# Passage into the last stage of a four-layer network: earlier weight splits, table loads in pauses, a new order of the first units

## The chip, the cores and the metric

The kernel runs on one core of a Trainium2 chip. The metric is the device time of one execution in microseconds (us). The engines of the core work side by side, each through its own list of instructions, and wait for each other by semaphores: TensorE (PE) multiplies, VectorE (DVE) and ScalarE (ACT) work on vectors and read TensorE's results from PSUM, GpSimd (POOL) works in SBUF, SyncE (SP) issues transfers.

## The reference

Four layers in turn on an input of 2 x 512 x 256, each added to its input and followed by a layer norm: an attention with ALiBi, a mixture of 8 experts, a gated linear attention, and last a block with an attention of its own (16 heads of 128) and a mixture of experts. The change lies where the attention of this last block passes to its experts:

```python
ao = jnp.einsum('bhqk,bkhd->bqhd', attn, v).reshape(b, s, H * HD) @ wo
x = x + ao
h = rmsnorm(x, ln2_w)
t = h.reshape(-1, d)
logits = t @ gate_w.T
probs = jax.nn.softmax(logits, axis=-1)
topv, topi = jax.lax.top_k(probs, K)          # K = 6 of E = 16
topv = topv / jnp.sum(topv, axis=-1, keepdims=True)
cw = jnp.zeros((T, E), t.dtype).at[jnp.arange(T)[:, None], topi].add(topv)
g = jnp.einsum('td,eid->eti', t, eg_w)        # I = 176
u = jnp.einsum('td,eid->eti', t, eu_w)
hh = jax.nn.silu(g) * u
routed = jnp.einsum('eti,edi,te->td', hh, ed_w, cw)
shared = jax.nn.silu(t @ sg_w.T) * (t @ su_w.T) @ sd_w.T
out = x + (routed + shared).reshape(b, s, d)
```

## The kernel before

Every product of this block is made of three matmuls: an fp32 operand is split into a high part (a rounded copy) and a low part (the operand minus the high part), and high by high, high by low and low by high are summed.

**Stage D, the attention.** 32 heads (16 of each of the 2 batches) of 4 query tiles each are 128 steps N. At a step TensorE transposes the exponentials (L1194), makes a part of the projections of the next heads and the scores of step N + 2 (L1185); VectorE takes the maxima (L1427), the reciprocal of the row sums (L1433) and the normalisation (L1436), and makes the low parts. `project_out(n)` (L1224) multiplies the output of head n by its rows of wo. GpSimd (`pool_d`) splits the raw weights of each pair of heads, one 128x256 part per step. After the steps VectorE and ScalarE make the second rmsnorm of batch 0: `act_root` takes the root, `dve_scale` scales four tiles (L1302, semaphore `hn_ready`), TensorE transposes them (L1263, `pe_e_tokens`), ScalarE makes XT_high (L1275), VectorE XT_low (L1280). The last `project_out` stands behind these transposes, and needs AOT_low (L1446), which VectorE makes after the scalings. Then VectorE adds the output of batch 1 (L1452, `accumulate`) and goes through the same for batch 1.

**Stage E, the experts.** The intermediate features are cut into 25 chunks of 128 (3 of the shared expert with the router's rows in chunk 0, 22 of the routed ones). A unit u is a chunk and a batch; units 0 to 2 are chunks 0 to 2 of batch 0, units 3 to 5 the same of batch 1, then the batches alternate. For each unit TensorE makes gate and up (`G`, L1578, 12 matmuls of 512 columns), ScalarE silu (`silu`, L1538), VectorE the hidden product (`hidden`, L1715, or L1720 and L1725 with the combine weights in between), ScalarE HT_high (`high_h`, L1544), VectorE HT_low (`low_h`, L1730), and TensorE the down product (`D`, L1590, 6 matmuls), which is summed in PSUM over all chunks. The order of TensorE is written out by hand in `ORDER`: "G0 G1 X D0 G2 ...", where X is the transposes of batch 1, L the transposes of the logits (L1598), C that of the combine weights (L1604); from unit 9 on it is G(u) D(u-2). The logits leave PSUM with a copy (L1680, `logits_out`), `shift_logits` subtracts their maxima, ScalarE takes exp (L1555), `route` (L1695 to L1706) picks the 6 largest and scales them, and after C a copy (L1748) goes to DRAM and from there, spread over partitions, to the buffers CWX (L1121).

GpSimd (`pool_e`) splits each chunk of weights with a cast (L1671) and a subtraction (L1673) of 128x768, into 4 slots. SyncE loads the raw chunks into 2 buffers, each after the split of the chunk two before (`load_chunk`). ScalarE holds one set of function tables at a time; sqrt, silu and exp each need a load (ACT_TABLE_LOAD), which stands ahead of the first activation that needs it. `load_table` is an activation of one column that is there for its table alone.

Of the kernel before, what the change touches and what calls it, by code (L numbers as in the profile page):

```python
# [75 lines left out]
def program(nc, io, out):  # L76
    with ExitStack() as ctx:  # L77
# [23 lines left out]
        rstd = sb("rstd", [P, TT])  # L101
        var = sb("var", [P, TT])
        eps5 = sb("eps5", [P, 1])
        table_use = sb("table_use", [P, 1])
        negmax = sb("negmax", [P, 8])
        rowsum = sb("rowsum", [P, 8])
        rinv = sb("rinv", [P, 8])
# [265 lines left out]

        def load_table(function):

            nc.scalar.activation(table_use[:, :], eps5[:, :], function)

        def act_sqrt(act, phase):

# [925 lines left out]
        def act_d(act):  # L1305
# [64 lines left out]
            aot_high(HEADS - 1)  # L1370
            act_x_high(act, 2, XT_HL, 0, 0)
            act_root(act, 2, 1)
            act_e(act)

        def pt_block(pt, N):
# [9 lines left out]
        def dve_d(dve, own, add):  # L1385
# [111 lines left out]
            accumulate(1, 0)  # L1497
            accumulate(1, 1)
            mean_squares(1)
            dve_scale(dve, own, R, 2, 1)  # L1500
            dve_e(dve, own)


# [1 line left out]
        UNITS += [(c, b) for c in range(SHARED_CHUNKS, CHUNKS) for b in range(B)]  # L1505
        SHIFTED, EXPONENTIALS, WEIGHTS, WEIGHTS_TURNED, WEIGHTS_OUT = range(1, 6)
        LAST = len(UNITS)
        ORDER = "G0 G1 X D0 G2 D1 G3 L D2 G4 G5 C G6 D3 G7 D4 G8 D5 D6".split()
        for u in range(9, LAST):
            ORDER += [f"G{u}", f"D{u - 2}"]  # L1510
        ORDER += [f"D{LAST - 2}", f"D{LAST - 1}"]
# [4 lines left out]
        def downs_of(done):  # L1516

            return max(DOWNS.index(u) for u in done) + 1
# [13 lines left out]
        def act_e(act):  # L1532
            def silu(u):
                act.wait_ge(sem("e_gate"), u + 1)
                if u in FIRST_OF_BATCH:
                    act.wait_ge(sem("e_lt"), FIRST_OF_BATCH.index(u) + 1)
                wait(act, sem("e_h"), u - 1)
                nc.scalar.activation(SG1[:, u % 2, :], PS[:, u % 2, :], ACT.Silu).then_inc(sem("e_silu"), 1)  # L1538

            def high_h(u):  # L1540
                act.wait_ge(sem("e_h"), u + 1)
                if u >= HT_RING:
                    act.wait_ge(sem("e_down"), downs_of([u - HT_RING]))
                nc.scalar.activation(HT_HL[0][:, u % HT_RING, :], HB1[:, u % 2, :], ACT.Copy)\  # L1544
                    .then_inc(sem("e_ht"), 1)

            for u in range(len(UNITS)):
                silu(u)
                if u > 0:
                    high_h(u - 1)  # L1550
                if u == 2:
                    act_x_high(act, 3, XT_HL, 1, 6)
                if u == 4:
                    act.wait_ge(sem("e_routing"), SHIFTED)
                    nc.scalar.activation(cw, lg1, ACT.Exp).then_inc(sem("e_routing"), 1)  # L1555
            high_h(len(UNITS) - 1)
            for b in range(B):
                act.wait_ge(sem("e_down"), len(UNITS) - 1 + b)
                nc.scalar.activation(YT1[:, b, :, :], PS[:, 4 + 2 * b:6 + 2 * b, :], ACT.Copy).then_inc(sem("e_y_out"), 1)
            act_sqrt(act, 4)  # L1560
# [71 lines left out]
        def pool_d(pool):  # L1632

            def split(m, part):
                at = PART_AT[part]
                half = slice(at, at + D)
                if part[0] == "o":
                    raw = RAW_O[:, at - QKV_WORDS:at - QKV_WORDS + D]
                    pool.wait_ge(sem("wo_in"), 16 * m + 16)
                    wait(pool, sem("d_wo"), 2 * m - 2)  # L1640
                else:
                    raw = RAW_QKV[m % 2][:, half]
                    pool.wait_ge(sem(f"wd_in{m % 2}"), 16 * (m // 2) + 16)
                    if m >= 2:
                        last = ("v", 2 * m - 3) if part[0] == "v" else (part[0], 2 * m - 4 + int(part[1]))
                        pool.wait_ge(sem("d_pieced"), PIECE[last] + 1)
                nc.gpsimd.tensor_copy(WP[m % 2][0][:, half], raw).then_inc(sem("d_w_high"), 1)  # L1647
                pool.wait_ge(sem("d_w_high"), PART[m, part] + 1)
                nc.gpsimd.tensor_tensor(WP[m % 2][1][:, half], raw, WP[m % 2][0][:, half].bitcast(F32), ALU.subtract)\  # L1649
                    .then_inc(sem("d_w_split"), 1)  # L1650

            for m, part in PARTS[0:6]:
                split(m, part)
            pool.wait_ge(sem("c_copied"), TT)
            for m, part in PARTS[6:12]:
                split(m, part)
            for N in range(QT * HEADS):
                pool.wait_ge(sem("d_rinv"), min(N + 2, QT * HEADS))
                if (N // QT, N % QT) in STEP_PART:
                    split(*PARTS[STEP_PART[N // QT, N % QT]])  # L1660
            pool_e(pool)

        def pool_e(pool):

            for c in range(CHUNKS):
                pool.wait_ge(sem(f"w1_in{c % 2}"), 16 * (c // 2) + 16)
                if c in (2, 3):
                    pool.wait_ge(sem("d_wo"), HEADS - 2)
                if c >= 4:
                    pool.wait_ge(sem("e_down"), downs_of(chunk_units(c - 4)))  # L1670
                nc.gpsimd.tensor_copy(W_HL[c % 4][0][:, :], W1R[c % 2]).then_inc(sem("e_w_high"), 1)  # L1671
                pool.wait_ge(sem("e_w_high"), c + 1)
                nc.gpsimd.tensor_tensor(W_HL[c % 4][1][:, :], W1R[c % 2], W_HL[c % 4][0][:, :].bitcast(F32),  # L1673
                                        ALU.subtract).then_inc(sem("e_w_split"), 1)

        def dve_e(dve, own):
            def logits_out(b):
                u = FIRST_OF_BATCH[b]
                dve.wait_ge(sem("e_gate"), u + 1)
                nc.vector.tensor_copy(LT1[:, b * S:(b + 1) * S], PS[0:E1, u % 2, :]).then_inc(sem("e_lt"), 1)  # L1680

            def shift_logits():
                dve.wait_ge(sem("e_logits"), B)
                own.step(nc.vector.tensor_copy(lg1, PS[:, 7, 0:TT * E1].rearrange("p (t e) -> p t e", e=E1)))
# [24 lines left out]
            def hidden(u):  # L1709
                c, b = UNITS[u]  # L1710
                if u < ROUTED:
                    dve.wait_ge(sem("e_silu"), u + 1)
                    dve.wait_ge(sem("e_up"), u + 1)
                    wait(dve, sem("e_ht"), u - 1)
                    nc.vector.tensor_tensor(HB1[:, u % 2, :], SG1[:, u % 2, :], PS[:, 2 + u % 2, :], ALU.mult)\  # L1715
                        .then_inc(sem("e_h"), 1)
                    return
# [4 lines left out]
                dve.wait_ge(sem("e_silu"), u + 1)  # L1722
                dve.wait_ge(sem("e_scaled"), u + 1 - ROUTED)
                wait(dve, sem("e_ht"), u - 1)
                nc.vector.tensor_tensor(HB1[:, u % 2, :], SG1[:, u % 2, :], UA1[:, u % 2, :], ALU.mult)\  # L1725
                    .then_inc(sem("e_h"), 1)

# [4 lines left out]
                    .then_inc(sem("e_ht_low"), 1)  # L1732

            for u in range(len(UNITS)):
                if u in FIRST_OF_BATCH:
                    logits_out(FIRST_OF_BATCH.index(u))
                hidden(u)
                if u > 0:
                    low_h(u - 1)
                if u == 2:  # L1740
                    dve_x_low(dve, 3, XT_HL, 1, 6)
                if u == 3:
                    shift_logits()
                if u == 4:
                    route()
                if u == 5:
                    dve.wait_ge(sem("e_routing"), WEIGHTS_TURNED)
                    nc.vector.tensor_copy(CWT, PS[:, 7, 0:P]).then_inc(sem("e_routing"), 1)  # L1748
                if u == 5:
# [599 lines left out]
```

## Time and profile before

| | us |
|---|---|
| median of 3 runs | 1049.23 |
| lowest and highest | 1047.59, 1050.88 |
| the profiled execution | 1045.45 |
| its span | 1043.6 |
| TensorE busy, share of the span | 961.6, 92% |
| VectorE busy | 618.4, 59% |
| ScalarE busy | 405.4, 39% |
| GpSimd busy | 299.6, 29% |

The span is the time from the first to the last instruction in the profile. A busy time is the sum over an engine's instructions; matmuls overlap in it, so the start of one to the start of the next (0.23 us at 512 columns) is what one costs TensorE, and the 0.39 us of a row is its whole passage.

### The profile page before, as it was taken

The numbers are of one execution on the slowest core, as the hardware profiler recorded it, in microseconds if no ns is written. First come the engines' busy times: TensorE is split into PE (matmuls) and PEld (weight loads), VectorE is DVE, ScalarE is ACT, GpSimd is POOL, SyncE is SP. The second block draws the span as 40 slices with busy tenths as digits, with TensorE's granted clock in tenths as the row PEclk, the third lists the DMA queues.
The fourth block names the chain that finished last, engine by engine and source line by source line (L and its number), as shares of the span: only waits on it lengthen the run. The fifth ranks groups of instructions, "written<-read, shape, count | busy, mean of one in ns | idle before, by whom it ended". The sixth has DMA issues, their size and how long they took to land. (4 is left out here: it accounts for less than half of the span.)

```text
span 1043.6 us, 15874 instructions
## 1 busy us (share of the span) xinstructions
PE 961.6 (92%) x5575; PEld 709.9 (68%) x5576; DVE 618.4 (59%) x1314; ACT 405.4 (39%) x850; POOL 299.6 (29%) x399
## 2 busy tenths in 40 slices
PE   9789899999759998799999999999997799999994
PEld 4445556666524555588888888888886678888883
DVE  4777171222154577777777778777776565454455
ACT  4256622121216133455455555454554232222222
POOL 4421002000050434144333433343314033433320
PEclk9999999999979999999999999999999899999998
DMA  7845551011131000111111111111011034333411
GB/s 220 256 127 183 206 182 51 20 46 41 49 135 46 1 2 31 37 45 42 41 42 41 41 61 62 42 41 41 12 41 41 20 106 130 106 106 120 122 46 41
DMA packets 40787, 78.90 MB, mean 76 GB/s; under 512 B 5976, under 2 KB 25576, under 8 KB 40648
## 3 DMA queue, kind: packets, MB, share of 16 engines
q1 hardware_dynamic: 35880, 67.98, 19.9%
q0 software_dynamic: 3024, 8.31, 2.5%
q10 hardware_dynamic: 1808, 1.62, 0.6%
q8 instruction: 45, 0.74, 0.3%
q14 instruction: 30, 0.25, 0.1%
HBM read 68.60 MB, written 9.24 MB: 75 GB/s over the span
## 5 line engine op out<-in xcount | busy, mean ns | idle before, releaser
L1647 POOL CAST WP_high<-A 128x256 fp32r<-128x256 f32 x128 | 53.0, 414 | 239.1 <-DVE rinv L1433 230.9
L1333 ACT ACTIVATE A<-PS,negmax 128x128 f32<-128x128 f32 (+3 forms) x128 | 67.6, 528 | 129.7 <-DVE negmax L1427 129.7
L1649 POOL TENSOR_TENSOR WP_low<-A,WP_high 128x256 fp32r<-128x256 f32 x128 | 98.6, 771 | 10.2
L1538 ACT ACTIVATE A<-PS 128x512 f32<-128x512 f32 x50 | 29.8, 598 | 143.3 <-PE PS L1578 143.3
L1720 DVE TENSOR_TENSOR A<-PS,A 128x512 f32<-128x512 f32 x44 | 30.4, 691 | 84.9 <-PE PS L1578 80.8
L1578 PE MATMUL PS<-XT_high,W_high 128*128 128x512 f32 x200 | 78.7, 394 | 0.0
L1578 PE MATMUL PS<-XT_high,W_low 128*128 128x512 f32 x200 | 78.5, 393 | 0.0
L1578 PE MATMUL PS<-XT_low,W_high 128*128 128x512 f32 x200 | 78.4, 392 | 0.0
L1436 DVE TENSOR_SCALAR A<-A,rinv 128x128 f32<-128x128 f32 (+3 forms) x128 | 74.8, 584 | 4.5
L1671 POOL CAST W_high<-A 128x768 fp32r<-128x768 f32 x25 | 29.9, 1196 | 139.7 <-PE PS L1590 126.9
L1194 PE MATMUL PS<-ident,A 128*128 128x128 f32 x320 | 59.0, 283 | 11.4 <-DVE A L1436 11.3
L1419 DVE SCALAR_TENSOR_TENSOR QK_low<-PS,QK_high 128x512 fp32r<-128x512 f32 x64 | 43.9, 686 | 35.1 <-ACT QK_high L1325 35.1
L2152 DVE TENSOR_REDUCE negmax<-PS 128x1 f32<-128x384 f32 (+3 forms) x88 | 53.5, 637 | 18.5 <-PE PS L1941 18.1
L1427 DVE TENSOR_REDUCE negmax<-PS 128x1 f32<-128x128 f32 (+3 forms) x128 | 61.4, 479 | 1.0 <-PE PS L1187 1.0
L1441 DVE TENSOR_TENSOR PT_low<-PS,PT_high 128x128 fp32r<-128x128 f32 (+3 forms) x128 | 61.2, 478 | 0.8 <-ACT PT_high L1340 0.8
L1172 PE MATMUL PS<-XTD_high,WP_high 128*128 128x512 f32 x128 | 55.9, 437 | 3.6 <-DVE QK_low L1419 1.8
L1340 ACT ACTIVATE PT_high<-PS 128x128 fp32r<-128x128 f32 (+3 forms) x128 | 55.0, 430 | 8.0 <-PE PS L1194 8.0
L1325 ACT ACTIVATE QK_high<-PS 128x512 fp32r<-128x512 f32 x64 | 38.2, 597 | 42.6 <-PE PS L1172 42.3
L488 PE MATMUL PS<-A 128*128 x120 | 54.2, 595 | 0.0
L662 DVE TENSOR_TENSOR A<-A,PS 128x512 f32<-128x512 f32 x23 | 15.8, 688 | 64.6 <-PE PS L488 64.6
L2100 ACT ACTIVATE A<-PS 128x1024 f32<-128x1024 f32 (+3 forms) x64 | 42.6, 706 | 25.7 <-PE PS L1970 23.0
L1433 DVE RECIPROCAL rinv<-rowsum 128x1 f32<-128x1 f32 x128 | 20.9, 164 | 52.1 <-ACT A L1333 47.8
(282 smaller groups left out, 2572.4 us busy)
## 6 DMA issues: line engine op xcount, KB each, us to landing
A<-in_w_qkv SPq DMA_DIRECT2D x16, 768.0 KB, 4.5
A<-in_w_chunks SPq DMA_DIRECT2D x25, 384.0 KB, 3.2
A<-in_L_w_gate_up SPq DMA_DIRECT2D x8, 1024.0 KB, 5.0
A<-in_L_w_down SPq DMA_DIRECT2D x8, 512.0 KB, 6.6
A<-in_w_o SPq DMA_DIRECT2D x16, 256.0 KB, 2.6
A<-cw_rows SPq DMA_DIRECT2D x8, 512.0 KB, 4.2
qk_parts<-A SPq DMA_DIRECT2D x8, 384.0 KB, 3.2
A<-qk_parts SPq DMA_DIRECT2D x18, 128.0 KB, 5.9
```

The costliest lines, as they stand in the source:

```text
L488: ins = nc.tensor.matmul(PS[:, 2 * g + p, :], XT[:, k, n * P:(n + 1) * P] if shared else XIT[:, p, k, :], A[:, bass.ds(at + (k * 2 + g) * ...
L1172: ins = nc.tensor.matmul(PS[:, bank, :], WP[m % 2][w][:, w_at:w_at + P], XTD_HL[x][:, k, b * S:(b + 1) * S], start=k == 0 and x + w == 0, ...
L1194: ins = nc.tensor.transpose(PS[:, 2 + N % 2, j * P:(j + 1) * P], PB1[:, N % 4, j * P:(j + 1) * P], ident[:, :])
L1333: nc.scalar.activation(PB1[:, N % 4, 0:w], PS[:, N % 2, 0:w], ACT.Exp, bias=negmax[:, N % 8:N % 8 + 1], accum_out=rowsum[:, N % 8:N % 8 + ...
L1340: nc.scalar.activation(pt_block(PT_HL[0], N), turned(N), ACT.Copy).then_inc(sem("d_pt_high"), 1)
L1427: nc.vector.tensor_reduce(negmax[:, N % 8:N % 8 + 1], PS[:, N % 2, 0:(N % QT + 1) * P], AX_X, ALU.max, negate=True).then_inc(sem("d_max"), 1)
L1436: nc.vector.tensor_scalar(PB1[:, N % 4, 0:w], PB1[:, N % 4, 0:w], rinv[:, N % 8:N % 8 + 1], None, ALU.mult).then_inc(sem("d_norm"), 1)
L1441: nc.vector.tensor_tensor(pt_block(PT_HL[1], N), turned(N), pt_block(PT_HL[0], N).bitcast(F32), ALU.subtract).then_inc(sem("d_pt_low"), 1)
L1578: ins = nc.tensor.matmul(PS[:, 2 * g + u % 2, :], W_HL[c % 4][w][:, at:at + P], XT_HL[x][:, k, b * S:(b + 1) * S], start=k == 0 and x + w ...
L1647: nc.gpsimd.tensor_copy(WP[m % 2][0][:, half], raw).then_inc(sem("d_w_high"), 1)
L1649: nc.gpsimd.tensor_tensor(WP[m % 2][1][:, half], raw, WP[m % 2][0][:, half].bitcast(F32), ALU.subtract)\
L2152: nc.vector.tensor_reduce(negmax0[:, b, at:at + (n - 1) * QT + 1:QT], PS[:, ring_bank(use), 0:n * w].rearrange("p (h k) -> p h k", h=n), AX_X,
```

## The change

- GpSimd: chunks 0 and 1 are split inside stage D, at the end of step N = 119, ahead of the last two parts of wo; chunks 2 and 3 wait for the four scaled tiles of batch 0 (`hn_ready`) besides what they waited for.
- ScalarE: silu's table is loaded by a `load_table` right after the second root; exp's after HT_high of unit 3 and silu's again after exp. For units 2, 3 and 4, `high_h(u - 1)` stands ahead of `silu(u)`, and exp stands ahead of `silu(4)`.
- VectorE: the copy of the logits of batch 0 stands ahead of the scalings of batch 1. For units 2, 3 and 4, `low_h(u - 1)` stands ahead of `hidden(u)`; `route` stands ahead of `low_h(3)` and `hidden(4)`; the copy after C stands behind `hidden(4)` instead of `low_h(4)`. `hidden(u)` waits for `low_h(u - 2)` too, as its input buffer is written again.
- TensorE: C stands between G4 and G5 instead of between G5 and G6.

```diff
@@ load_table
-            nc.scalar.activation(table_use[:, :], eps5[:, :], function)
+            at = [ACT.Sqrt, ACT.Silu, ACT.Exp].index(function)
+            nc.scalar.activation(table_use[:, at:at + 1], eps5[:, :], function)
@@ act_d
             act_root(act, 2, 1)
+            load_table(ACT.Silu)
             act_e(act)
@@ dve_d
             mean_squares(1)
+            logits_out(dve, 0)
             dve_scale(dve, own, R, 2, 1)
@@ ORDER
-        ORDER = "G0 G1 X D0 G2 D1 G3 L D2 G4 G5 C G6 D3 G7 D4 G8 D5 D6".split()
+        ORDER = "G0 G1 X D0 G2 D1 G3 L D2 G4 C G5 G6 D3 G7 D4 G8 D5 D6".split()
@@ act_e
             for u in range(len(UNITS)):
-                silu(u)
-                if u > 0:
+                if 2 <= u <= 4:
                     high_h(u - 1)
                 if u == 2:
                     act_x_high(act, 3, XT_HL, 1, 6)
                 if u == 4:
+                    load_table(ACT.Exp)
                     act.wait_ge(sem("e_routing"), SHIFTED)
                     nc.scalar.activation(cw, lg1, ACT.Exp).then_inc(sem("e_routing"), 1)
+                    load_table(ACT.Silu)
+                silu(u)
+                if u == 1 or u > 4:
+                    high_h(u - 1)
@@ pool_d
                     split(*PARTS[STEP_PART[N // QT, N % QT]])
+                if N == QT * (HEADS - 2) - 1:
+                    split_chunk(pool, 0)
+                    split_chunk(pool, 1)
             pool_e(pool)
+        def split_chunk(pool, c):
+            pool.wait_ge(sem(f"w1_in{c % 2}"), 16 * (c // 2) + 16)
+            if c in (2, 3):
+                pool.wait_ge(sem("d_wo"), HEADS - 2)
+                pool.wait_ge(sem("hn_ready"), TT + QT)
+            if c >= 4:
+                pool.wait_ge(sem("e_down"), downs_of(chunk_units(c - 4)))
...
@@ pool_e
-            for c in range(CHUNKS):
+            for c in range(2, CHUNKS):
+                split_chunk(pool, c)
@@ hidden, at both of its products
                 wait(dve, sem("e_ht"), u - 1)
+                wait(dve, sem("e_ht_low"), u - 1)
@@ dve_e
             for u in range(len(UNITS)):
-                if u in FIRST_OF_BATCH:
-                    logits_out(FIRST_OF_BATCH.index(u))
-                hidden(u)
-                if u > 0:
+                if u == FIRST_OF_BATCH[1]:
+                    logits_out(dve, 1)
+                if u == 4:
+                    route()
+                if 2 <= u <= 4:
                     low_h(u - 1)
                 if u == 2:
                     dve_x_low(dve, 3, XT_HL, 1, 6)
+                hidden(u)
+                if u == 1 or u > 4:
+                    low_h(u - 1)
                 if u == 3:
                     shift_logits()
                 if u == 4:
-                    route()
-                if u == 5:
                     dve.wait_ge(sem("e_routing"), WEIGHTS_TURNED)
                     nc.vector.tensor_copy(CWT, PS[:, 7, 0:P]).then_inc(sem("e_routing"), 1)
```

## Rows read from the trace of the kernel before

**Rows 1.** The chain that ended last: start, length, engine, instructions.
```profile
857.65 2.72 PE PS L1578 x12
```
**Rows 2.** Timeline of TensorE, 803 to 811 us: start, length, operation [idle before].
```profile
803.91 0.83 PE L1263 MATMUL PS<-ident,A 128*128 128x128 f32 x4
...
810.21 0.63 PE L1578 MATMUL PS<-XT_high,W_high 128*128 128x512 f32 x1
```
**Rows 3.** Timeline of TensorE, 816 to 844 us: X, D0, D1, D2, C.
```profile
816.37 1.04 PE L1263 MATMUL PS<-ident,A 128*128 128x128 f32 x8
821.02 0.50 PE L1590 MATMUL PS<-HT_high,W_high 128*128 128x512 f32 x1 [3.61 <-DVE HT_low L1730]
...
828.45 0.50 PE L1590 MATMUL PS<-HT_high,W_high 128*128 128x512 f32 x1 [1.44 <-DVE HT_low L1730]
...
834.27 0.50 PE L1590 MATMUL PS<-HT_high,W_high 128*128 128x512 f32 x1 [0.85 <-DVE HT_low L1730]
...
843.17 0.33 PE L1604 MATMUL PS<-ident,A 128*128 128x128 f32 x1 [1.80 <-DVE A L1706]
```
**Rows 4.** Stretches: busy time of each engine, then the granted clock of TensorE.
```profile
822.00:825.00 3.00, 3.00 (x8) 2.32 (x8) 0.00 (x0) 0.00 (x0) 0.00 (x0) 0.50 0.00 0
841.00:843.00 2.00, 0.37 (x2) 0.00 (x0) 1.90 (x21) 1.48 (x3) 0.00 (x0) 1.00 0.00 0
```
**Rows 5.** Timeline of GpSimd, 800 to 804 us.
```profile
800.82 0.83 POOL L1671 CAST W_high<-A 128x768 fp32r<-128x768 f32 x1
801.74 1.84 POOL L1673 TENSOR_TENSOR W_low<-A,W_high 128x768 fp32r<-128x768 f32 x1
```
**Rows 6.** Timeline of VectorE, 802 to 821 us; the first scaling alone, then merged.
```profile
802.13 1.73 DVE L1302 SCALAR_TENSOR_TENSOR A<-R,rms,biasrow 128x256 f32<-128x256 f32 x1
...
802.13 5.03 DVE L1302 SCALAR_TENSOR_TENSOR A<-R,rms,biasrow 128x256 f32<-128x256 f32 x4
...
808.75 1.22 DVE L1280 TENSOR_TENSOR XT_low<-PS,XT_high 128x1024 fp32r<-128x1024 f32 x1 [0.99 <-ACT XT_high L1275]
...
814.63 1.68 DVE L1302 SCALAR_TENSOR_TENSOR A<-R,rms,biasrow 128x256 f32<-128x256 f32 x4
816.22 0.67 DVE L1680 COPY A<-PS 16x512 f32<-16x512 f32 x1
818.89 1.28 DVE L1715 TENSOR_TENSOR A<-A,PS 128x512 f32<-128x512 f32 x2 [2.00 <-ACT A L1538]
```
**Rows 7.** Timeline of ScalarE, 807 to 840 us.
```profile
807.69 1.02 ACT L1275 ACTIVATE XT_high<-PS 128x1024 fp32r<-128x1024 f32 x1 [3.20 <-PE PS L1263]
...
838.46 1.28 ACT L1555 ACT_TABLE_LOAD   x1
839.75 0.31 ACT L1555 ACTIVATE A<-A 128x128 f32<-128x128 f32 x1
```
**Rows 8.** Timeline of VectorE, 840 to 851 us: route, the turned weights, hidden(6).
```profile
840.10 0.71 DVE L1695 MAX8 mx<-A 128x8 f32<-128x16 f32 x8
...
844.23 0.28 DVE L1748 COPY A<-PS 128x128 f32<-128x128 f32 x1
...
850.22 0.69 DVE L1720 TENSOR_TENSOR A<-PS,A 128x512 f32<-128x512 f32 x1 [3.50 <-DMA A<-cw_rows]
```
**Rows 9.** Timelines of VectorE and TensorE, steps 120 to 123.
```profile
779.83 0.16 DVE L1433 RECIPROCAL rinv<-rowsum 128x1 f32<-128x1 f32 x1
...
787.16 0.51 PE L1194 MATMUL PS<-ident,A 128*128 128x128 f32 x3
...
789.40 0.66 PE L1194 MATMUL PS<-ident,A 128*128 128x128 f32 x4 [1.37 <-DVE A L1436]
```
**Rows 10.** Timelines of VectorE, GpSimd and TensorE in the even beat, 943 to 946 us.
```profile
943.39 0.68 DVE L1730 TENSOR_TENSOR HT_low<-A,HT_high 128x512 fp32r<-128x512 f32 x1
...
943.46 1.30 POOL L1671 CAST W_high<-A 128x768 fp32r<-128x768 f32 x1 [4.93 <-PE PS L1590]
...
945.88 0.39 PE L1590 MATMUL PS<-HT_high,W_high 128*128 128x512 f32 x1
```

More of the change, by code:

```diff
@@ L103, in program @@
         eps5 = sb("eps5", [P, 1])
-        table_use = sb("table_use", [P, 1])
+        table_use = sb("table_use", [P, 3])
         negmax = sb("negmax", [P, 8])
@@ L1660, in pool_d, with logits_out @@
                     split(*PARTS[STEP_PART[N // QT, N % QT]])
+                if N == QT * (HEADS - 2) - 1:
+                    split_chunk(pool, 0)
+                    split_chunk(pool, 1)
             pool_e(pool)
-        def pool_e(pool):
-            for c in range(CHUNKS):
[L1666 to L1674, printed above, removed]
+        def split_chunk(pool, c):
[5 more added lines that the diff above has]
+                pool.wait_ge(sem("e_down"), downs_of(chunk_units(c - 4)))
+            nc.gpsimd.tensor_copy(W_HL[c % 4][0][:, :], W1R[c % 2]).then_inc(sem("e_w_high"), 1)
+            pool.wait_ge(sem("e_w_high"), c + 1)
+            nc.gpsimd.tensor_tensor(W_HL[c % 4][1][:, :], W1R[c % 2], W_HL[c % 4][0][:, :].bitcast(F32),
+                                    ALU.subtract).then_inc(sem("e_w_split"), 1)
+        def pool_e(pool):
+            for c in range(2, CHUNKS):
+                split_chunk(pool, c)
+        def logits_out(dve, b):
+            u = FIRST_OF_BATCH[b]
+            dve.wait_ge(sem("e_gate"), u + 1)
+            nc.vector.tensor_copy(LT1[:, b * S:(b + 1) * S], PS[0:E1, u % 2, :]).then_inc(sem("e_lt"), 1)
         def dve_e(dve, own):
[L1677 to L1680, printed above, removed]
             def shift_logits():
@@ L1724, in hidden @@
                 wait(dve, sem("e_ht"), u - 1)
+                wait(dve, sem("e_ht_low"), u - 1)
                 nc.vector.tensor_tensor(HB1[:, u % 2, :], SG1[:, u % 2, :], UA1[:, u % 2, :], ALU.mult)\
```

## The prediction

> **What bounds the kernel now.** I read the chain of work that ended last first. From 857 us to the end of the last gate-up group it is TensorE alone: a unit of the last stage is a gate-up group of 12 matmuls (2.72 us, [rows 1]) and a down group of 6, which takes half of that, 1.36 us. G9, the first gate-up group of the even beat, starts at 857.65 [rows 1], and the same piece comes every 4.08 us up to G49. 50 units cost 204 us, and no edit here removes a matmul. What can be gained is where TensorE stands still or runs at the lower clock between the last heads of the attention and the point where this beat is reached, that is ahead of G9. So I went on to the timeline of each engine from 780 to 862 us. TensorE begins the transposes of batch 0 at 803.91 and G0 only at 810.21 [rows 2], 6.3 us for some 2.5 us of work between them. Then it waits before D0, D1, D2 and the transpose of the combine weights (C) for 3.61, 1.44, 0.85 and 1.80 us [rows 3]. It also loses time to its clock: the granted clock was 0.50 (1.2 GHz) at 822 to 825 us, after the pause of 3.61 us, and 1.00 at 841 to 843 us, in the pause of 1.80 us [rows 4]. Below, an event "moves to" a time of the profiled execution (span 1043.6 us, device time 1045.45 us).
>
> **Part a, the splits.** GpSimd splits chunks 0 to 3 back to back, chunk 1 from 800.82 [rows 5]. The first of the four scalings of batch 0 (L1302) starts at 802.13 while a subtraction of GpSimd, 801.74 to 803.58 [rows 5], is running, and takes 1.73 us. The four together take 5.03 us; the same four for batch 1, with GpSimd idle, take 1.68 us [rows 6]. So a VectorE instruction with two SBUF operands waits here for the end of a running GpSimd instruction. XT_low, which reads PSUM and SBUF, took 1.22 us under the same neighbour [rows 6]; I take it as not delayed. The Trainium skill (SBUF — State Buffer, Who interferes with whom) says that VectorE and GpSimd share a port pair under an exclusive lock, held for the whole instruction, and that only VectorE's two-input or two-port instructions take part. The trace agrees: 803.86 is 0.28 us after GpSimd's end. That rule speaks against this change too, as the normalisation L1436 of the heads, to which two splits are moved, is of that kind; its price is worked out from rows below.
>
> After the change chunks 2 and 3 wait for the four scalings, which then end at 802.13 + 1.68 = 803.81. The next limit is TensorE, which begins the transposes at 803.91 anyway [rows 2]; eight take 1.04 us when nothing holds them [rows 3], to 804.95. XT_high (1.02 us, [rows 7]) ends at 806.05, XT_low (1.22) at 807.3; before it ended at 808.75 + 1.22 = 809.97. AOT_low no longer stands behind late scalings, so the last project_out runs from about 805.2 to 806.7, under cover of XT_high. Gain at XT_low: 2.67 us. G0, which began at 810.21, moves to 807.35. GpSimd's chunks 2 and 3 then run from 804.1 to about 809.7, ahead of the scalings of batch 1, and G2 needs chunk 2 only past 815, so they cost nothing; if they had to end before G1, the first half of this gain would be lost.
>
> **Part b, to D0.** Before, D0 begins 821.02 - 809.97 = 11.05 us after XT_low. The chain is accumulate, statistics, root, four scalings, copy of the logits (L1680, 0.67 us), table load for silu (1.28), silu, two hidden products, HT_low, D0 [rows 3, 6, 7]. Afterwards (1) accumulate need not wait 0.48 us for the slow project_out; (2) the copy of the logits goes ahead of the scalings and fills the 0.43 us in which VectorE waited for ScalarE's root: it delays them by 0.24 us; (3) the silu table loads right after the root, under the scalings, and both silus are done when they end. The scalings ended at 816.31, and D0 came 4.71 us later; now it comes after two hidden products (1.28 us, [rows 6]), one HT_low and the hand-over, about 2.0 us. Gain 0.48 - 0.24 + 2.71 = 2.95 us, so D0 moves to 807.3 + 8.1 = 815.4. The copy waits for G0's first half, ready near 808.9; VectorE gets there at 810.8, so this added wait is empty. What queues behind it are the scalings, hence X: the rows come at 812.2 to 813.4 and TensorE reaches X at 812.8, so X waits some 0.5 us, under D0's wait. The pause before D0 is then 815.4 - 813.7 = 1.7 us instead of 3.61.
>
> **Part c, D0 to D2.** From D0 to D1 took 828.45 - 821.02 = 7.43 us for 4.08 us of work [rows 3]: 1.44 is the wait for HT_low(1), which stood behind hidden(2) and so behind all of G2; 1.9 is mostly the clock of 822 to 825 us [rows 4]. With low_h(1) and high_h(1) ahead of unit 2, the wait goes. The clock is bounded by 0 and 1.9: a pause of 1.80 left it at 1.00, one of 3.61 brought it down; mine is 1.7 in one piece and stands nearer to the first, so I take 0. Gain 3.35 - 0.05 = 3.3. D1 to D2 took 5.82 us; the work in it (D1, G3, eight small transposes L) is 4.85. HT_low(2) now needs only the copy of the logits of batch 1, made at G3's half, and is ready when L ends. Gain 0.95. D2 moves to 824.3.
>
> **Part d, routing, and on to G9.** D2 to G9 took 857.65 - 834.27 = 23.4 us [rows 1, 3] for 20.4 of work; the difference is the wait of 1.80, C itself, a short wait for D6 and what each restart costs. Now C stands after G4. Route starts once exp is done: VectorE finishes the shift at 825.35, ScalarE's high_h(3) at 825.05; the exp table load and its reading (the load took 1.28 us, [rows 7], and the next instruction began 1.29 us after it) plus the 0.2 us dummy end at 826.5, half of it under the shift; exp ends at 826.8. Route took from 840.10 to just before C at 843.17, 3.0 us [rows 3, 8], so C comes at 829.95, while G4 ends at 828.4: the pause is 1.55 us, about as before. The silu table load (1.28 plus 0.2) lies under route. C to G9 then runs through: G5 to G8 and D3 to D6 are 16.3 us. Sum 1.36 + 2.72 + 1.55 + 16.3 and 0.45 for C and restarts = 22.4, gain 1.0 us. D3 waits for the copy of the turned weights (831.6), two units early. The combine weights landed 5.7 us after that copy (850.22 against 844.51, [rows 8]), so at 837.3; hidden(6) and its stall behind chunk 4 end at 840.4, and low_h(6), behind chunk 5, at 844.8. D6 is due at 845.1, so it just fits; D7 is due at 849.2 against 849.35, which costs 0.15 us. The Trainium skill (ScalarE: Activation LUTs, What ACT_TABLE_LOAD costs) gives about 2.66 us for a switch, its drain included. By that figure exp, route and C would come some 1.4 us later, an estimate from that page, and the total gain would be 9.0. The trace differs: load plus start of the next instruction is 1.29 us, and the sum uses this.
>
> **Part e, the price in the heads.** Chunks 0 and 1 now start at the reciprocal of step 120 (779.83 + 0.16, [rows 9]), so at about 780.3, and hold GpSimd to 785.9; the last two pair splits follow to 788.5, before project_out needs them. Their subtractions run at about 781.2 to 783.05 and 784.05 to 785.9. L1436 of step 121 is held by the first and ends 0.9 us later, while TensorE is busy with the pieces of head 31. L1436 of step 122 is held by the second and ends at 786.3, and its transposes are due at 787.16 only [rows 9]. VectorE then runs about 0.2 us late into step 123, whose transposes TensorE awaited already (1.37 us, at 789.40, [rows 9]). From there on each step waits for the chain, so this delay reaches the end. Bounds: 0, and 1.7 us if GpSimd is slower by a quarter (one cast took 1.30 instead of 0.83 beside VectorE, [rows 5, 10]) and step 123 is held as well. I take 0.3, by the schedule. The two waits on HT_low before hidden are on VectorE's own, older instruction: nothing.
>
> **Sum.** 2.67 + 2.95 + 3.3 + 0.95 + 1.0 - 0.15 - 0.3 = 10.4 us. Everything after G9 keeps its distances, as TensorE sets the beat and the splits start from its D groups. The profiled 1045.45 becomes 1035.0. That run lies 3.8 us below the median of the three (1047.59 to 1050.88), so I subtract from the median: 1049.23 - 10.4 = 1038.8 us. Differences below 0.3% (3.1 us) can't be told from no change.
>
> **The rivals.**
> 1. The clock falls after D0 all the same (22%). For it: three small pauses, 0.5 at X and 1.7 before D0, come close together. Against it: 1.80 us at full clock. Price 1.9: gain 8.5, 1040.7 us.
> 2. The chunk splits hold back the heads more (13%): step 123 or 124 is caught too. For it: the long 1.8 us subtractions now run where there were short ones or none. Price 1.7 instead of 0.3: gain 9.0, 1040.2 us. With rival 1 as well, 1042.1.
> 3. Combine weights or the stalls of VectorE behind GpSimd make D6 and D7 late (10%): hidden(6) waited 3.5 us for the transfer before [rows 8], and my margin is 0.3 us. One more stall of 1.8 us: gain 8.7, 1040.5 us.
> 4. The dummy activations don't keep the table, which is loaded again where it was (5%): silu(0) ends 1.1 us later at D0, and exp and silu(4) another 1.3: gain 8.0, 1041.2 us.
> 5. It ends slower (4%): the beat of the last stage meets GpSimd in another phase. HT_low ends at 943.39 + 0.68 = 944.07 and its down group starts at 945.88, a slack of 1.81 us [rows 10]. If each of the 22 later chunks stalled it by a whole cast and subtraction, 1.30 + 1.84 = 3.14 us [rows 5, 10], TensorE would lose 1.33 us each, 29 us: 1068 us. It decides from 0.5 us per chunk over the slack. Against it: GpSimd is released by TensorE's own down groups, so the phase can't move.
>
> The forecast itself has 40%, with its own range 1036.5 to 1040.5; 6% is left for what I don't see. The range reaches down to 1035.5 (the pause at C gone, 1.5 us, and the spread of the median, 1.6 us) and up to 1043.5 (rivals 1 and 2 together and that spread). Faster 0.92, same 0.04, slower 0.04.
>
> **What the profile will show.** Four L1302 in about 1.7 us near 802; GpSimd splitting at 780 to 786 and chunk 2 only after those; G0 about 2.7 us earlier; table loads ahead of the waits; a pause below 2 us before D0, none before D1 and D2, one of about 1.5 at C; the granted clock at 1.00 from G0 on; G9 about 10.4 us earlier. A gap in steps 121 to 124 longer than before, a clock of 0.50 after D0, or a wait for D6 would make it wrong by the prices above.

## The result and the profile after

The changed kernel takes 1037.99 us (median of 5 runs, 1036.27 to 1041.65) against 1049.23 before (5 runs, 1047.59 to 1051.42). The ratio is 0.9901, 95% interval 0.9875 to 0.9926: 11.2 us less at the medians, and 7.8 to 13.1 us by the interval (1 less the ratio, times 1049.23). The forecast was 1038.8. The profiled execution took 1036.27, with a span of 1034.4 against 1043.6.

The two traces differ before the change begins: the reciprocal of step 120, the last event that both kernels share, is at 779.83 before and at 780.95 after, and in the traces of the experiments anywhere from 780.58 to 791.58. So all places below are counted from it, and where even that is disturbed, from the start of G0. An event's place is its start in the timeline less that of the reciprocal. Counted so, G12, in the even beat, comes at 89.89 us before and at 79.57 after: the passage is 10.32 us shorter.

TensorE after, the rows that answer to [rows 2] and [rows 3]: the transposes of batch 0, the last project_out, G0, then D0, D1, D2 and C (L1585 is the gate-up, L1597 the down product, L1611 is C).

```profile
805.10 1.07 PE L1264 MATMUL PS<-ident,A 128*128 128x128 f32 x8
806.69 0.39 PE L1225 MATMUL PS<-WP_high,AOT_high 128*128 128x256 f32 x1 [0.52 <-DVE AOT_low L1448]
...
808.54 0.50 PE L1585 MATMUL PS<-XT_high,W_high 128*128 128x512 f32 x1 [0.16 <-DVE XT_low L1281]
...
816.46 0.50 PE L1597 MATMUL PS<-HT_high,W_high 128*128 128x512 f32 x1 [1.31 <-DVE HT_low L1748]
...
820.72 0.39 PE L1597 MATMUL PS<-HT_high,W_high 128*128 128x512 f32 x1
...
825.48 0.50 PE L1597 MATMUL PS<-HT_high,W_high 128*128 128x512 f32 x1
...
831.22 0.33 PE L1611 MATMUL PS<-ident,A 128*128 128x128 f32 x1 [1.35 <-DVE A L1722]
```

The wait within the transposes is gone, the pause before D0 has shrunk from 3.61 to 1.31 us, and D1 and D2 wait for nothing. The granted clock after D0, which [rows 4] had at 0.50, by stretches (the column behind POOL):

```profile
816.50:820.00 3.50, 3.50 (x15) 2.88 (x16) 1.74 (x2) 1.14 (x2) 0.00 (x0) 1.00 0.00 0
820.00:825.00 5.00, 5.00 (x24) 3.87 (x23) 1.97 (x3) 1.39 (x3) 0.00 (x0) 1.00 0.00 0
```

VectorE after. The first two rows are the normalisations of steps 121 and 122, the third the four scalings of batch 0, then XT_low, the copy of the logits, the scalings of batch 1, two hidden products ([rows 6]) and the start of route ([rows 8]):

```profile
783.29 0.96 DVE L1438 TENSOR_SCALAR A<-A,rinv 128x256 f32<-128x256 f32 x1
785.86 1.22 DVE L1438 TENSOR_SCALAR A<-A,rinv 128x384 f32<-128x384 f32 x1
...
803.51 1.67 DVE L1303 SCALAR_TENSOR_TENSOR A<-R,rms,biasrow 128x256 f32<-128x256 f32 x4
807.26 1.22 DVE L1281 TENSOR_TENSOR XT_low<-PS,XT_high 128x1024 fp32r<-128x1024 f32 x1 [0.63 <-ACT XT_high L1276]
811.88 0.67 DVE L1695 COPY A<-PS 16x512 f32<-16x512 f32 x1
812.67 1.67 DVE L1303 SCALAR_TENSOR_TENSOR A<-R,rms,biasrow 128x256 f32<-128x256 f32 x4
814.33 1.28 DVE L1732 TENSOR_TENSOR A<-A,PS 128x512 f32<-128x512 f32 x2
828.15 0.71 DVE L1711 MAX8 mx<-A 128x8 f32<-128x16 f32 x8 [1.56 <-ACT A L1558]
```

GpSimd after, the subtractions of chunks 0 and 1, then chunk 2, which now waits for the scalings ([rows 5]):

```profile
782.26 1.83 POOL L1683 TENSOR_TENSOR W_low<-A,W_high 128x768 fp32r<-128x768 f32 x1
784.04 0.90 POOL L1681 CAST W_high<-A 128x768 fp32r<-128x768 f32 x1
785.02 1.84 POOL L1683 TENSOR_TENSOR W_low<-A,W_high 128x768 fp32r<-128x768 f32 x1
...
805.34 0.83 POOL L1681 CAST W_high<-A 128x768 fp32r<-128x768 f32 x1 [16.04 <-DVE A L1303]
```

The scalings take 1.67 us instead of 5.03; in their place L1438 takes 0.96 and 1.22 us, each ending 0.16 and 0.22 us after a subtraction of GpSimd (784.09 and 786.86); instructions of the same sizes take 0.35 and 0.42 us where GpSimd is idle. By the lock that the prediction cited from the Trainium skill (SBUF — State Buffer, Who interferes with whom), this is the same wait at another place, and the trace agrees.

The gain by stretches, in us (predicted, measured): to G0 with the heads' price, 2.4 and 2.79 (30.38 to 27.59); on to D0, 2.95 and 2.89; D0 to D1, 3.3 and 3.17; D1 to D2, 0.95 and 1.06; D2 to G9, 1.0 and 0.91; behind it, to G12, -0.15 and -0.50. Of the 2.79 us, 0.2 are chance: the stretch from step 127 to the transposes of batch 0 took 5.36 us for 5.55 before (the last section has this stretch in the other traces), the heads cost 0.27, and from the transposes to G0 it is 3.44 us instead of 6.30, 2.86 less. The last difference is the chain of the changed kernel between 841 and 854 us, on SyncE's queue and in the chain that ended last:

```profile
841.32 0.34 SPq L1117 DMA_DIRECT2D A<-in_w_chunks  x1
841.70 0.90 SPq L1122 DMA_DIRECT2D A<-cw_rows  x2
```
```profile
842.17 5.91 DMA A<-cw_rows
...
850.14 0.69 DVE HT_low L1748
...
850.87 1.65 PE PS L1597 x6
```

The combine weights of chunk 4 stand in SyncE's queue behind the load of chunk 6, and so behind GpSimd's split of chunk 4. They land at 848.09, and D7 comes 0.37 us late, where the old passage, being longer, hid it. In a second trace of the same kernel they had landed by 849.97, 0.33 us ahead of G9 and not 0.4 behind it. D7 is only 0.14 us late there, behind a second product of unit 8 that takes 1.75 us beside GpSimd's subtraction. G9 of the first trace, then G9 and D7 of the second:

```profile
847.78 0.39 PE L1585 MATMUL PS<-XT_high,W_high 128*128 128x512 f32 x1
```
```profile
850.30 0.39 PE L1585 MATMUL PS<-XT_high,W_high 128*128 128x512 f32 x1
...
853.16 0.50 PE L1597 MATMUL PS<-HT_high,W_high 128*128 128x512 f32 x1
```

So the changed kernel repeats G12 at 51.98 and 51.77 us from G0, and a difference of 0.2 us in G12 means nothing below; D0 repeats within 0.01 us (7.92 and 7.91).

### The profile page after: what moved, and what is told of

It reads as the page before. It is cut to its first block, busy times and chain, and to the rows that moved or that the text cites. A ratio compares the mean times of both kernels' runs of the same rounds, so it can differ in the third digit from the quotient of the medians.

```text
span 1034.4 us, 15925 instructions
## 1 busy us (share of the span) xinstructions
PE 959.2 (93%) x5575; PEld 708.6 (69%) x5576; DVE 617.2 (60%) x1314; ACT 406.0 (39%) x853; POOL 298.3 (29%) x399
## 3 DMA queue, kind: packets, MB, share of 16 engines
q10 hardware_dynamic: 1808, 1.62, 0.6%
## 4 chain that ended last, share of the span: by engine, by line
PE 46%; DVE 12%; issue 5%; ACT 3%; DMA 1%; POOL 0%; ACTq 0%; SPq 0%; DVEq 0%; POOLq 0%
PE PS L1585 11%; PE PS L1173 8%; PE PS L1597 6%; PE PS L1225 5%; PE PS L1209 4%; PE PS L1195 3%; PE PS L1186 3%; DVE negmax L1429 2%; DVE A L1438 2%; ACT QK_high L1326 2%; PE PS L799 1%; ACT A L1334 1%; PE PS L809 1%; PE PS L819 1%; PE PS L1887 1%
## 5 line engine op out<-in xcount | busy, mean ns | idle before, releaser
L1438 DVE TENSOR_SCALAR A<-A,rinv 128x128 f32<-128x128 f32 (+3 forms) x128 | 76.0, 594 | 4.5
L1585 PE MATMUL PS<-XT_high,W_high 128*128 128x512 f32 x200 | 78.0, 390 | 0.2 <-DVE XT_low L1281 0.2
L1585 PE MATMUL PS<-XT_high,W_low 128*128 128x512 f32 x200 | 77.8, 389 | 0.0
L1585 PE MATMUL PS<-XT_low,W_high 128*128 128x512 f32 x200 | 77.8, 389 | 0.0
```

The lines of the kernel that those rows point to most:

```text
L1438: nc.vector.tensor_scalar(PB1[:, N % 4, 0:w], PB1[:, N % 4, 0:w], rinv[:, N % 8:N % 8 + 1], None, ALU.mult).then_inc(sem("d_norm"), 1)
L1585: ins = nc.tensor.matmul(PS[:, 2 * g + u % 2, :], W_HL[c % 4][w][:, at:at + P], XT_HL[x][:, k, b * S:(b + 1) * S], start=k == 0 and x + w ...
```

## The experiments

Places are us after the reciprocal of step 120; "from G0" is said where it is meant. There is one trace of each, and there are timed runs where a ratio is given.

**The splits alone.** The kernel before with only these edits:

```diff
+                if N == QT * (HEADS - 2) - 1:
+                    split_chunk(pool, 0)
+                    split_chunk(pool, 1)
...
+                pool.wait_ge(sem("hn_ready"), TT + QT)
```

> The kernel before with the two GpSimd edits alone (chunks 0 and 1 split after step 119, chunks 2 and 3 behind the scalings). My account: counted from the reciprocal of step 120, G0 starts at 27.6 us as in the changed kernel (30.4 before), D0 about 3.1 us earlier than before (38.1 against 41.2, the 0.48 us wait for the slow project_out goes too), and from D0 on all distances are those of before, with the clock falling after the pause before D0 again, since that pause stays above 3 us. G12, at 89.9 before, comes at 86.8: about 3 us gained, ratio 0.997. Rival (the parts only pay together, as the next wait takes over): D0 stays at 41 and the ratio is 1.000. Rival (the heads pay more for the splits): G0 at 29 or later.

G0 at 27.65, D0 at 38.11, G12 at 86.94: 2.95 us gained, ratio 0.9973 (0.9948 to 0.9999; 3 rounds). The pause before D0 is 3.85 us and D0 to D1 takes 7.41 us, as before. Part a is worth its 3 us alone. TensorE of this kernel, D0, and the stretch behind it:

```profile
819.80 0.50 PE L1590 MATMUL PS<-HT_high,W_high 128*128 128x512 f32 x1 [3.85 <-DVE HT_low L1738]
```
```profile
820.80:823.80 3.00, 3.00 (x8) 2.34 (x7) 0.00 (x0) 0.00 (x0) 0.00 (x0) 0.50 0.00 0
```

**Chunks 0 and 1 after the last step again.**

```diff
-                if N == QT * (HEADS - 2) - 1:
-                    split_chunk(pool, 0)
-                    split_chunk(pool, 1)
-            for c in range(2, CHUNKS):
+            for c in range(CHUNKS):
```

> The changed kernel with chunks 0 and 1 split after the last step again (near 18.3 us on the clock that starts at the reciprocal of step 120), chunks 2 and 3 still behind the scalings. My account: the heads get their 0.27 us back (step 123 at 9.57), but chunk 1's subtraction, about 21.9 to 23.7 us, holds the first scaling, which ends near 24.0; the other three end near 25.2 since chunk 2 waits for them. Row 4 is then awaited by the transposes for about 0.3 us, XT_low comes some 0.3 us later than in the changed kernel, and chunks 0 and 1 are ready ahead of G0. So G12 at 79.5 to 79.9, against 79.57: the early split is worth nothing by itself, and the new wait of chunks 2 and 3 is the whole of part a. Rival (the early split is what pays): G12 at 81 or later.

G12 at 80.08, 0.2 above what I expected. Step 123 is back at 9.57, and the scalings take 3.26 us; from the transposes of batch 0 to G0 it is 3.63 us instead of 3.44. But between step 127 and those transposes it lost 0.45 us to a longer stretch at the low clock (5.81 against 5.36 us), which has nothing to do with the edit. Without that the two kernels are within 0.1 us (0.3 by the second trace of the changed kernel): the early split as such is worth next to nothing here; the wait of chunks 2 and 3 for `hn_ready` is what pays.

```profile
805.40 3.26 DVE L1303 SCALAR_TENSOR_TENSOR A<-R,rms,biasrow 128x256 f32<-128x256 f32 x4
```

**Chunks 0 and 1 one head later.**

```diff
-                if N == QT * (HEADS - 2) - 1:
+                if N == QT * (HEADS - 1) - 1:
```

> The changed kernel with chunks 0 and 1 split one head later, after step 123, where TensorE has no projections of a next head to do and awaits each normalisation. My account of part e (the cover is TensorE's work on the pieces of head 31): the two subtractions of 1.84 us now hold L1436 of steps 124 to 126, and 1 to 2.5 us of it reach the end: G0 at 28.6 to 30.1 instead of 27.59, G12 at 80.6 to 82.1. Rival (VectorE has slack there as well, the stalls cost nothing wherever they are): G0 at 27.3, since step 123 gets its 0.27 us back.

G0 at 28.68, G12 at 80.46, just under the range. The same two subtractions now cost: TensorE waits 0.27 and 0.89 us more, before the transposes of steps 125 and 126, for normalisations held to 0.90 and 1.20 us. Step 127 comes at 19.86 instead of 18.79, so the price at this place is 1.3 us (step 123 is 0.27 earlier), against 0.27 at the place of the change. The lengths of the stalls are the same; what differs is TensorE's work on the pieces of head 31. VectorE and TensorE of this kernel:

```profile
794.22 0.90 DVE L1438 TENSOR_SCALAR A<-A,rinv 128x256 f32<-128x256 f32 x1
796.73 1.20 DVE L1438 TENSOR_SCALAR A<-A,rinv 128x384 f32<-128x384 f32 x1
```
```profile
795.18 0.44 PE L1195 MATMUL PS<-ident,A 128*128 128x128 f32 x2 [0.27 <-DVE A L1438]
797.98 0.55 PE L1195 MATMUL PS<-ident,A 128*128 128x128 f32 x3 [0.89 <-DVE A L1438]
```

**The old order of the units.** All of `silu`, `high_h`, `hidden`, `low_h`, route and C as before:

```diff
-                if 2 <= u <= 4:
-                    low_h(u - 1)
...
+                hidden(u)
+                if u > 0:
+                    low_h(u - 1)
...
-        ORDER = "... D2 G4 C G5 G6 D3 ..."
+        ORDER = "... D2 G4 G5 C G6 D3 ..."
```

> The changed kernel with the order of units 2 to 5 on ScalarE and VectorE, of the routing and of C as before; splits, silu table and logits copy as changed. My account: D0 at 35.5 as in the changed kernel; then the waits of before return, D1 1.44 and D2 0.85 us, and C 1.8. The pause before D0 stays 1.3 us, so if the low clock was owed to the pause of 3.61 us, D0 to D1 takes 5.6 us (4.1 of work, 1.44 of wait) and not 7.43. G12 at 35.5 + 5.6 + 5.8 + 23.2 + 12.24 = 82.4, so 2.8 us of part c and d belong to the order and 1.9 to the clock. Rival (the clock falls because of the many short pauses): D0 to D1 takes 7.4, G12 at 84.2.

D0 at 35.50, D0 to D1 5.84 us, G12 at 83.01. D1 waits 1.44 and D2 0.84 us again, as before, but the clock holds at 1.00. So of the 3.17 us between D0 and D1, 1.58 belong to the order, and 1.57 (7.41 in the first experiment against 5.84) to the clock, that is to the shorter pause before D0. It came 0.6 us later than expected: 0.24 of it between D0 and D1, and 0.4 from D2 to G9, where D6 waits 0.47 us (0.20 before) and C 1.89 (1.80 before).

```profile
817.25 0.50 PE L1595 MATMUL PS<-HT_high,W_high 128*128 128x512 f32 x1 [1.30 <-DVE HT_low L1746]
823.09 0.50 PE L1595 MATMUL PS<-HT_high,W_high 128*128 128x512 f32 x1 [1.44 <-DVE HT_low L1746]
```
```profile
817.20:820.20 3.00, 2.94 (x13) 2.43 (x14) 0.00 (x1) 0.00 (x0) 0.00 (x0) 1.00 0.00 0
```

**No table activations.**

```diff
             act_root(act, 2, 1)
-            load_table(ACT.Silu)
...
-                    load_table(ACT.Exp)
-                    load_table(ACT.Silu)
```

> The changed kernel without its three new table activations (silu after the second root, exp and silu in unit 4); the loads then stand ahead of the first activation that needs them. My account: as the logits are copied before the scalings, silu(0) can begin its load at about 31.6 us (clock from the reciprocal of step 120) and both silus are done at 34.0, so D0 comes only 0.1 to 0.3 us later than 35.51; exp begins its load when the shift ends, 0.2 us later than now. So G12 at 79.8 to 80.1 against 79.57: the tables in pauses are worth under 0.5 us beside the moved copy. Rival (my prediction's step b, which gave the table load its 1.28 us as a term of its own): G12 at 80.8 or later.

From G0, D0 comes at 8.14 us against 7.92, and G12 at 51.85 against 51.98. The loads simply run where their functions are; of the 0.2 us at D0 half is given back by C (a wait of 1.26 us for 1.35), and D7 is 0.14 us late, as in the second trace of the changed kernel (G12 at 51.77). G12 is at 79.90 and not at 79.57 only because of the clock ahead of G0. The three activations bring nothing that can be seen in G12, as long as the copy of the logits is early.

**The copy of the logits late.**

```diff
-            logits_out(dve, 0)
             dve_scale(dve, own, R, 2, 1)
+            logits_out(dve, 0)
```

> The changed kernel with the copy of the logits of batch 0 behind the scalings again, the silu table loaded after the root. My account: the scalings end 0.3 to 0.6 us earlier, the copy ends at about 33.4 us and the silus at 34.5; hidden(0) begins at 34.1 instead of 33.4, so D0 at 36.1 to 36.5 against 35.51, G12 at 80.2 to 80.6. The pause before D0 grows to about 2 us; if only a long pause brings the clock down, D0 to D1 stays at 4.3. Rival: D0 unchanged (the table alone hides everything); or the clock falls and D0 to D1 takes 5.8 to 6.2.

D0 is at 37.08, from G0 9.19 against 7.92: 1.27 us, more than I expected. The pause is 2.57 us, the clock holds (4.25 us from D0 to D1). From G0, G12 is 1.09 us later (1.30 against the second trace).

**Both undone.**

```diff
-            logits_out(dve, 0)
             dve_scale(dve, own, R, 2, 1)
+            logits_out(dve, 0)
...
-            load_table(ACT.Silu)
...
-                    load_table(ACT.Exp)
...
-                    load_table(ACT.Silu)
```

> The changed kernel with both undone: the copy of the logits behind the scalings and no new table activations. My account: copy, table load (1.28 us), silu stand one after the other behind the scalings again, D0 at 37.3 to 37.7 against 35.51; more than the two single undoings together (about 0.2 and 0.8), as either of them hides much of what the other hides. The pause before D0 is then 3.1 to 3.4 us, near the 3.61 of before, after which the clock fell: I expect D0 to D1 at 5.9 us, and 4.3 if the clock holds. G12 at 83 or, with the clock held, 81.6. Rival (the edits add up): D0 at 36.6.

From G0, D0 comes at 10.44 (2.52 us later, more than 0.22 + 1.27), the pause is 3.81 us, the clock falls, D0 to D1 takes 6.59, and G12 is 4.56 us later (4.77 against the second trace). Table and copy hide the same span: either does for most of it, and only without both do pause and low clock come back. D0 of this kernel and the stretch behind it, then the same of the kernel with the late copy alone:

```profile
818.04 0.79 PE L1594 MATMUL PS<-HT_high,W_high 128*128 128x512 f32 x1 [3.81 <-DVE HT_low L1745]
```
```profile
818.92:821.92 3.00, 3.00 (x8) 2.32 (x8) 1.11 (x1) 0.00 (x0) 0.00 (x0) 0.50 0.00 0
```
```profile
821.92 0.51 PE L1597 MATMUL PS<-HT_high,W_high 128*128 128x512 f32 x1 [2.57 <-DVE HT_low L1748]
```
```profile
822.84:825.84 3.00, 3.00 (x15) 2.46 (x14) 1.07 (x1) 0.60 (x1) 0.00 (x0) 1.00 0.00 0
```

**C behind G5.**

```diff
-        ORDER = "... D2 G4 C G5 G6 D3 ..."
+        ORDER = "... D2 G4 G5 C G6 D3 ..."
```

> The changed kernel with C behind G5 again, as before. My account: G5 covers the 1.35 us in which TensorE waits for route, so G6 comes 1.35 us earlier, at 51.9 instead of 53.21. The copy after C, the transfer and hidden(6) come 1.8 us later, but D6 had to wait only behind GpSimd's splits, so it is due at 64.1 and ready at about 64.3. G12 at 78.0 to 78.6 against 79.57: the new place of C costs about 1.3 us. Rival (C was moved because the combine weights bind): D6 waits 1.5 us or more and G12 is at 79.5 or later.

From G0, G12 comes at 50.15 against 51.98: 1.83 us gained, or 1.62 against the second trace. TensorE no longer waits at C, the later combine weights hold nothing (D6 waits for nothing), and D7 is only 0.15 us late. So the new place of C was a loss inside the change. By the first trace it came 0.5 us better than my account: 0.22 by D7, which by chance was later in that trace, and 0.26 ahead of G9, which the pause at C cost TensorE besides its idle time. Its rows are those of its second trace, further down.

**The transfers in another order, with C behind G5 and without.**

```diff
             for c in range(SHARED_CHUNKS, CHUNKS):
-                load_combine(c)
+                if c != SHARED_CHUNKS + 1:
+                    load_combine(c)
+                if c == SHARED_CHUNKS:
+                    load_combine(c + 1)
```

> The changed kernel with the one edit of the order of transfers (combine weights of chunk 4 ahead of the load of chunk 6). My account: hidden(8) no longer waits, D7 comes right behind G9, G12 at 79.2 against 79.57. Chunk 6 lands as before. Rival (the wait for D7 is owed to VectorE behind GpSimd's split of chunk 6, not to the transfer): G12 at 79.5.

> A version meant to beat both kernels: the changed kernel with C behind G5, and with SyncE issuing the combine weights of chunk 4 ahead of the load of chunk 6 (in the changed kernel they stand behind it and so behind GpSimd's split of chunk 4: issued at 60.75 us, landed at 67.1, D7 was late by 0.37). My account: 1.35 us from the pause at C and 0.37 from D7: G12 at 77.9 against 79.57 (before 89.89), so 1.7 us, a ratio to the kernel before of 0.988 to 0.989; to be told from the changed kernel's 0.990 only by the trace. Rival (the later combine weights of chunk 3 take back what C gave): G12 at 79 or later.

Alone it takes 0.48 us from the changed kernel (G12 at 51.50 from G0), 0.27 against its second trace, and D7 follows G9 at once. With C behind G5 it doesn't add: G12 at 50.54, worse than 50.15, because D6 now waits 0.40 us: HT_low of unit 5 and the second product of unit 7 fall under GpSimd's cast and subtraction of chunk 5 (845.23 to 848.37), and take 1.31 and 1.56 us for 0.68. The version with C alone doesn't wait there, because its first product of unit 6 begins earlier, at 30.32 us from G0 instead of 31.19. In both versions SyncE issues the combine weights of chunk 3 at 26.74 us from G0; here those of chunk 4 are issued right behind them, and the product that waits for the former begins 4.45 us after the issue instead of 3.58. HT_low of unit 6 then ends 36.75 us from G0 and not at 36.10, while D6 is due at 36.24. VectorE of the version with both edits stands below, with its D6. Six runs gave a median of 1036.98; one of them took 2409.55 us and is left out of the ratio, 0.9867 (0.9819 to 0.9916). The median of the other five is 1035.80.

```profile
843.96 0.69 DVE L1740 TENSOR_TENSOR A<-PS,A 128x512 f32<-128x512 f32 x1 [3.33 <-DMA A<-cw_rows]
...
845.35 1.31 DVE L1751 TENSOR_TENSOR HT_low<-A,HT_high 128x512 fp32r<-128x512 f32 x1
...
847.36 1.56 DVE L1746 TENSOR_TENSOR A<-A 128x512 f32<-128x512 f32 x1
848.84 0.68 DVE L1751 TENSOR_TENSOR HT_low<-A,HT_high 128x512 fp32r<-128x512 f32 x1
```
```profile
849.58 0.50 PE L1600 MATMUL PS<-HT_high,W_high 128*128 128x512 f32 x1 [0.40 <-DVE HT_low L1751]
```

**C behind G5 and the changed kernel, timed side by side** (no further edit).

> The version that the traces show as the quickest (the changed kernel with C behind G5), now timed. Counted from G0 its G12 came at 50.15 us, against 51.98 in the changed kernel. My account: the trace repeats this within 0.1 us; the ratio to the kernel before is 0.988 to 0.989, too near the changed kernel's 0.990 for the times to part them. Rival (the gain of 1.8 us was a chance of one execution): G12 at 51 us or more after G0.

> The changed kernel unaltered, timed beside the version above on one chip, and a second look at its clock. My account: from G0 on it repeats its distances (D0 7.9, G12 52.0 us) with the granted clock at 1.00 after D0, as the pause before D0 is 1.3 us; the stretch from the transposes of step 127 to those of batch 0 may differ by up to 1.5 us, because after the same pause of 1.91 us the clock fell in most traces and held in two. Ratio to before 0.989 to 0.991. Rival (the clock after D0 is a matter of chance as well): D0 to D1 takes 5.9 us instead of 4.3.

From G0, G12 comes at 50.14 us with C behind G5, as in its first trace (50.15), and at 51.77 in the changed kernel, 0.21 less than in its first, by D7. So the gain of C's old place is 1.6 to 1.8 us in two traces of either. G0 and G12 with C behind G5, then the same of the changed kernel:

```profile
819.59 0.50 PE L1585 MATMUL PS<-XT_high,W_high 128*128 128x512 f32 x1 [0.15 <-DVE XT_low L1281]
...
869.73 0.39 PE L1585 MATMUL PS<-XT_high,W_high 128*128 128x512 f32 x1
```
```profile
811.04 0.50 PE L1585 MATMUL PS<-XT_high,W_high 128*128 128x512 f32 x1 [0.16 <-DVE XT_low L1281]
...
862.81 0.39 PE L1585 MATMUL PS<-XT_high,W_high 128*128 128x512 f32 x1
```

The ratios are 0.9907 (0.9880 to 0.9935) and 0.9912 (0.9883 to 0.9942), medians 1038.36 and 1038.73: the times don't part the two, as 12 runs of either spread over 10 us and more. In the changed kernel's second trace the pause before D0 was again 1.31 us and the clock held again.

## Why the prediction was right, and where it was not

The time was right, and for the most part by the mechanisms named; the working of three terms was not. That the trace gives 10.32 us for the forecast 10.4 is partly luck: the stretches miss by -0.35 to +0.4 us each and cancel, and one stretch ahead of G0 varies by 1.4 us from execution to execution.

- Part a: right, 2.86 us from the transposes to G0 for 2.67. The scalings take 1.67 us, XT_low ends at 27.53 instead of 30.14 (808.48 less 780.95, 809.97 less 779.83). That the wait of chunks 2 and 3 pays and the early split does not was not worked out ahead; the prediction gave the gain to both together.
- Part b: the sum, 2.95, measured 2.89. Its items were not independent, as the prediction set them down: undone alone, the table costs 0.22 us at D0 and the copy 1.27, both together 2.52. The trace after loads the tables where the change puts them, so rival 4 (the table loaded again) did not come. It was priced at 1.1 us at D0 and 1.3 more in unit 4; with the loads back at their functions, the nearest to it that was run, they cost 0.22 and nothing.
- Part c: right in sign and size, 3.17 and 1.06. The clock, taken at full speed between the bounds 0 and 1.9, held, and gave 1.57 us of it. Where it fell in an experiment it cost 1.6 to 2.3 us. The reason given for it was thin. The prediction set its 1.7 us against one pause of 1.80 us with the clock at 1.00, and read past another in the same trace: after the pause of 1.91 us ahead of step 127, which ends at 798.36, the clock was low. The length of a pause alone did not settle it. The kernel before in that stretch:

```profile
798.00:802.00 4.00, 3.64 (x17) 3.29 (x18) 2.15 (x5) 2.73 (x5) 3.72 (x4) 0.57 0.04 7
```

- Part d: C waits 1.35 us, predicted 1.55; route takes 3.0 us as before. The prediction starts G9 at 857.65, the start of a piece of the chain, but its first matmul is at 857.48, so the 23.4 us are 23.21 and its term would have been 0.8; it measured 0.91. The lateness of D7, put at 0.15, measured 0.37 in the first trace (0.50 with the restart up to G12), 0.14 in the second, and up to 0.54 in the experiment without the early split. The prediction gave it to VectorE's stalls alone, which is what the second trace shows, and read past the queue of SyncE, in which the combine weights of chunk 4 wait for GpSimd; with the transfers in the other order, in one trace, D7 was not late at all. That is a small piece of rival 3, priced at 1.8 us. That C's new place is a loss of 1.6 to 1.8 us was in none of the terms, since the prediction compared its pause with the one before and not with none.
- The ScalarE switch: the trace after shows 1.28 us for a load and 0.02 until the next instruction, and C came by that. It did not come 1.4 us later, the estimate from the 2.66 us of a switch in the Trainium skill (ScalarE: Activation LUTs, What ACT_TABLE_LOAD costs); here the measurement decides. ScalarE after, around the second root and the silu table:

```profile
812.00 0.30 ACT L1272 ACTIVATE rms<-ms,eps 128x4 f32<-128x4 f32 x1 [4.77 <-DVE ms L1463]
812.31 1.28 ACT L377 ACT_TABLE_LOAD   x1
813.61 0.20 ACT L377 ACTIVATE table_use<-eps 128x1 f32<-128x1 f32 x1
```

- Part e: right, 0.27 for 0.3 (step 123 at 9.84 instead of 9.57), and the experiment one head later shows its reason. Rival 2, a larger price in the heads, came only there, with 1.3 us for 1.7.
- Rival 5 did not come: from G12 on the beat is 4.08 us as before.

## What to carry to other kernels

When GpSimd and VectorE share a stretch, ask of each VectorE instruction with two SBUF operands (or in the form of L1438) who waits for it: the same stalls of 0.55 to 0.8 us cost 0.27 us under TensorE's work and 1.3 us where TensorE waited. Edits that hide the same span don't add up, so undo them one by one and together before keeping them all; here the early split and the table activations brought next to nothing, and C's place cost 1.6 to 1.8 us, inside a change that gains 10. For gains of 1 or 2 us in 1040, measure in the trace from a common event, since the times spread over more.

## What the runs showed of the hardware

- The clock after a pause isn't fixed by its length alone. After the same pause of 1.91 us ahead of step 127 the clock fell in twelve of the fourteen traces and held in two. The stretch from there to the transposes of batch 0 took 5.55 us in the kernel before, 5.36 in the changed kernel, 4.46 and 4.45 in two experiments with the same instructions in it (those with both undone and with C behind G5), and 5.86 in the second trace of the changed kernel. That is 1.4 us of chance in every comparison that spans it. What decides it stays open. The second trace of the changed kernel, in two stretches, and then the kernel with both undone in the same place (the clock is the column behind POOL):

```profile
798.00:802.00 4.00, 2.04 (x14) 1.39 (x14) 2.48 (x7) 2.50 (x7) 0.00 (x0) 1.00 0.01 2
802.00:806.00 4.00, 3.60 (x18) 3.26 (x17) 2.57 (x7) 2.27 (x4) 0.00 (x0) 0.57 0.00 0
```
```profile
799.70:803.70 4.00, 3.58 (x24) 3.22 (x25) 2.57 (x6) 2.38 (x5) 0.00 (x0) 1.00 0.00 0
```

- Before D0, pauses of 1.25 to 2.57 us left the clock at 1.00 in all eleven traces that had them, and pauses of 3.61 to 3.85 us brought it down in all three.
